# A recurrent step that forms r's argument in front of the softmax sum's reciprocal, and applies half the reciprocal as the scale column of r's tanh

**Profile.** How to read it: one execution, slowest core, us unless ns; L and a number is a source line. 1 busy time by engine, 2 the same in 40 slices (tenths; PEclk the granted TensorE clock), 3 DMA queues, 4 the chain that set the end, 5 groups by cost and what they waited for, 6 DMA issues and landing times. The chain is left out here.

```text
span 2821.0 us, 137474 instructions
## 1 busy us (share of the span) xinstructions
PE 2447.3 (87%) x57364; PEld 1663.9 (59%) x57364; DVE 1887.3 (67%) x7210; ACT 1567.0 (56%) x5258; POOL 1002.9 (36%) x2005
## 2 busy tenths in 40 slices
PE   6999999988988999798999897998879777666669
PEld 4666666666555555565555565666656545444449
DVE  4666666775553777677677677777767766776553
ACT  4777777643453666576666575666657443333322
POOL 2000000042110676466677465566636311001026
PEclk9999999999999999999999999999999999999989
DMA  4000000000012000011100010100001000000013
GB/s 155 5 5 5 5 8 5 2 12 5 14 37 72 24 19 15 11 43 31 27 17 15 14 44 23 27 11 14 8 7 43 6 20 7 6 7 7 6 49 88
DMA packets 51898, 64.80 MB, mean 23 GB/s; under 512 B 7432, under 2 KB 36560, under 8 KB 51152
## 3 DMA queue, kind: packets, MB, share of 16 engines
q1 hardware_dynamic: 47184, 50.32, 5.9%
q0 software_dynamic: 4096, 5.67, 1.0%
HBM read 46.38 MB, written 9.60 MB: 20 GB/s over the span
## 5 line engine op out<-in xcount | busy, mean ns | idle before, releaser
L2330 POOL TENSOR_TENSOR gru_terms<-gru_states,gru_signs 128x8 f32<-128x8 f32 x512 | 104.3, 204 | 687.6 <-DVE gru_states L2614 687.1
L2068 PE MATMUL gru_ps_sr<-score_w,gru_states 128*32 128x78 f32 x4096 | 175.1, 243 | 183.3 <-DVE gru_states L2614 173.7
L2248 ACT ACTIVATE gru_p_t<-gru_ps_tc,gru_negmax 128x12 f32<-128x12 f32 x512 | 138.9, 271 | 338.6 <-DVE gru_negmax L2583 322.0
L2251 ACT ACTIVATE gru_th_r<-gru_pre_r 128x32 f32<-128x32 f32 x512 | 119.2, 233 | 303.5 <-DVE gru_pre_r L2596 303.4
L2304 POOL TENSOR_SCALAR bg_probs<-bg_probs,bg_arsum 128x256 f32<-128x256 f32 (+2 forms) x192 | 240.9, 1255 | 86.4 <-DVE gru_c_in L2603 80.4
L1818 PE MATMUL gru_ps_tc<-ctx_gate_w,gru_p_t 128*4 128x64 f32 x12288 | 267.8, 219 | 2.0 <-issue 1.9
L1818 PE MATMUL gru_ps_sr<-ctx_gate_w,gru_p_t 128*4 128x34 f32 x12288 | 189.4, 194 | 78.7 <-ACT gru_p_t L2248 76.3
L2068 PEld LDWEIGHTS gru_ps_sr<-score_w,gru_states 128*32 128x32 f32 x4096 | 81.0, 107 | 292.2 <-DVE gru_states L2614 273.9
L313 ACT ACTIVATE self_probs<-self_sc,self_negmax 128x512 f32<-128x512 f32 x256 | 176.7, 698 | 112.1 <-DVE self_negmax L351 112.1
L1818 PEld LDWEIGHTS gru_ps_sr<-ctx_gate_w,gru_p_t 128*4 128x4 f32 x12288 | 120.1, 86 | 196.9 <-ACT gru_p_t L2248 179.9
L351 DVE TENSOR_REDUCE self_negmax<-self_sc 128x1 f32<-128x512 f32 x256 | 158.9, 683 | 109.4 <-PE self_sc L236 109.4
(11 more groups left out here) (433 smaller groups left out, 6510.0 us busy)
## 6 DMA issues: line engine op xcount, KB each, us to landing
bg_w<-in_moe_w SPq DMA_DIRECT2D x48, 256.0 KB, 3.2
bg_wa<-in_wqkv SPq DMA_DIRECT2D x24, 192.0 KB, 2.4
moe_w<-in_moe_w SPq DMA_DIRECT2D x16, 256.0 KB, 2.9
best_w_sb<-in_ec_w SPq DMA_DIRECT2D x16, 256.0 KB
x_products<-late SPq DMA_DIRECT2D x16, 240.0 KB, 2.4
late<-x_products SPq DMA_DIRECT2D x240, 16.0 KB
pair_w<-in_wqkv SPq DMA_DIRECT2D x16, 192.0 KB, 2.4
cross_scratch<-ctab_raw SPq DMA_DIRECT2D x16, 154.0 KB
```

The lines of the kernel that those rows point to most:

```text
L2068: last = pe.matmul(ps_s[32 * b:32 * b + 32, :], state(t)[:, b:b + 1].broadcast_to([P, 32]), score_w[:, b, 0:CTX + 1], start=True, stop=Tru ...
L2248: act.activation(p_t[:], ps_t, ACT.Exp, bias=negmax[:, 0:1]).then_inc(s_exp, 1)
L2251: act.activation(th_r[:, 1:64:2], pre_r[:], ACT.Tanh, scale=0.5).then_inc(s_thr, 1)
```

**Timings so far.**

| | us |
|---|---|
| time, median of 3 runs | 2823.57 (2823.46 to 2825.21) |
| the profiled execution's own time | 2822.87 |
| its span | 2821.0 |
| granted TensorE clock, mean of the span | 0.988 |
| PE busy | 2447.3 (87%) |
| DVE busy | 1887.3 (67%) |
| ACT busy | 1567.0 (56%) |
| POOL busy | 1002.9 (36%) |
| scan c_in (L2603), first and last start | 910.7 and 2706.2 |

**Task.**

```python
def step(h, x_t):
    proj = h @ W
    score = jnp.einsum('bsh,bh->bs', enc_hiddens, proj)
    attn = jax.nn.softmax(score, axis=-1)
    context = jnp.einsum('bs,bsh->bh', attn, enc_hiddens)
    inp = jnp.concatenate([x_t, context], axis=-1)
    gx = inp @ kernel + bias
    gh = h @ recurrent_kernel
    xz, xr, xh = (gx[:, :Hd], gx[:, Hd:2 * Hd], gx[:, 2 * Hd:])
    hz, hr, hh = (gh[:, :Hd], gh[:, Hd:2 * Hd], gh[:, 2 * Hd:])
    z = jax.nn.sigmoid(xz + hz)
    r = jax.nn.sigmoid(xr + hr)
    cand = jnp.tanh(xh + r * hh)
    h_new = z * h + (1.0 - z) * cand
    return (h_new, h_new)
```

**Change tried.** r's argument is formed as `own * total + product`, the whole of it times the softmax sum, before the reciprocal. The tanh of r then takes half the reciprocal as its scale, a column of 128x1, in place of the constant 0.5. For this the second of the two columns of ones in the gate table becomes 2, so that the one reciprocal over two elements gives 1/total and 1/(2 total).

```diff
@@ take_table, ahead of the recurrence
-                dve.tensor_copy(by_chunk[:, :, 32:GATE_C], key.rearrange("p (a b) -> p a b", a=1).broadcast_to([P, 4, 2]))
+                every_chunk = key.rearrange("p (a b) -> p a b", a=1).broadcast_to([P, 4, 1])
+                dve.tensor_copy(by_chunk[:, :, 32:33], every_chunk)
+                dve.tensor_scalar(by_chunk[:, :, 33:GATE_C], every_chunk, 2.0, None, ALU.mult)
@@ recurrence
-        negmax, rtotal = sb("negmax", 1), sb("rtotal", 1)
+        negmax, rtotal = sb("negmax", 1), sb("rtotal", 2)
@@ ScalarE, each step
                 after_exp(t)
+                act.wait_ge(s_rt, t + 1)
                 act.wait_ge(s_prer, t + 1)
-                act.activation(th_r[:, 1:64:2], pre_r[:], ACT.Tanh, scale=0.5).then_inc(s_thr, 1)
+                act.activation(th_r[:, 1:64:2], pre_r[:], ACT.Tanh, scale=rtotal[:, 1:2]).then_inc(s_thr, 1)
@@ VectorE, each step
                 dve.wait_ge(s_rmm, t + 1)
-                dve.reciprocal(rtotal[:], ps_total).then_inc(s_rt, 1)
+                dve.wait_ge(s_own, t + 1)
+                dve.scalar_tensor_tensor(out=pre_r[:], in0=own[:, 0:64:2], scalar=ps_total, in1=ps_r[:, 0:32],
+                                         op0=ALU.mult, op1=ALU.add).then_inc(s_prer, 1)
+                dve.reciprocal(rtotal[:], ps_r[:, 32:GATE_C]).then_inc(s_rt, 1)
                 dve.wait_ge(s_rt, t + 1)
-                dve.wait_ge(s_own, t + 1)
-                dve.scalar_tensor_tensor(out=pre_r[:], in0=ps_r[:, 0:32], scalar=rtotal[:, 0:1], in1=own[:, 0:64:2],
-                                         op0=ALU.mult, op1=ALU.add).then_inc(s_prer, 1)
                 dve.wait_ge(s_czmm, t + 1)
                 dve.scalar_tensor_tensor(out=c_and_z, in0=ps_cz, scalar=rtotal[:, 0:1], in1=own[:, 64:192:2],
                                          op0=ALU.mult, op1=ALU.add).then_inc(s_precz, 1)
```

**After the run.** Change in run time: +0.68%.

| | before | after |
|---|---|---|
| time, median, us | 2823.52 (2822.61 to 2825.21) | 2844.68 (2839.24 to 2844.76) |
| ratio | | 1.0068, 95% interval 1.0056 to 1.0081 |
| span of the profiled execution, us | 2821.0 | 2842.9 |
| first and last start of the scan c_in, us | 910.7 and 2706.2 | 914.6 and 2726.2 |

The change costs 21 us. Of the 21.9 us between the two spans, 3.9 lie ahead of the first scan, 16.1 in the 511 steps between first and last scan (1795.5 before, 1811.6 after), 1.9 behind them. The scan named here forms the argument of the candidate; the c and z arguments are the one VectorE operation (gru_own<-gru_ps_tc in the rows) that scales and adds what the candidate and z need.

What follows compares the result with a forecast made beforehand. Each of 512 serial steps was taken as latency-bound between VectorE and ScalarE. A 5 us gain left after the column and a 5 us loss in 46 steps cancelled; 5 us for PSUM leaned to 2828 us, range 2808 to 2850.

Steps and rivals of the forecast that it cites:

- the price of a scalar read from PSUM: In r's argument: its scalar now comes from PSUM, unpriced; 10 ns on the chain in 512 steps is 5 us.
- r's argument first shortens the way to the scan by 0.08 us: Between r's products and the scan: th_r ends at 0.61, scan starts near 0.67; 0.08 us a step, at most 41 us.
- the column makes r's tanh 84 ns longer and eats the gain: In r's tanh: 84 ns more for the scale column, scan at 0.74 against 0.75; gain left 0.01 us a step, 5 us.
- the c and z arguments follow at 0.37, as now: Behind the reciprocal, which ends at 0.34: the c and z arguments start at 0.37, unchanged, and end at 0.64.
- in 46 steps VectorE comes late from own: At the chain's start: pre_r, now first, waits for own's end; scan roughly 0.1 us later in 46 steps, 5 us in all.

**Why the prediction of slightly slower had the right side, and where its steps failed.**

The prediction was 2828 us, with slower as the likeliest outcome; the kernel became 21 us slower, 2844.68. The side was right by luck. The prediction's terms summed to no change, and it leaned to slower for the price of a scalar read from PSUM, which did not show; the mechanism at work was not among its terms.

**The main cause.** In each step the scan that forms the candidate's argument starts 0.03 us later, because the c and z arguments (the VectorE operation that scales and adds what the candidate and z need) now stand behind two waits, and the wait written second costs 0.07 us more than one written first. The times below count from the first VectorE operation behind TensorE's products for r, as medians of 512 steps. In the kernel before, the c and z arguments stood behind one wait, for TensorE's products; r's argument in front of them had taken the wait for the reciprocal. With r's argument ahead of the reciprocal, that wait moved to them, and the products' wait became the second of two. They start at 0.396 instead of 0.371, end at 0.680 instead of 0.647, and the scan starts at 0.783 instead of 0.753. In 480 of the 512 steps the scan's shift is under 0.1 us, and these sum to 15.1 us; the trace has 16.1 us more between first and last scan.

Four kernels that differ in the order of operations and of waits show the rule. In the first two r's tanh takes the constant 0.5, so that r's argument is left undivided by the softmax sum. The products end at 0.26 in all of them; their signal releases the arguments 0.07 behind that end as first wait and 0.14 as second. The reciprocal's does so 0.03 behind its end as first and 0.10 as second. The later of the two decides:

| kernel | reciprocal ends | products let start | reciprocal lets start | c and z arguments start |
|---|---|---|---|---|
| reciprocal first, constant scale: wait for reciprocal, then products | 0.171 | 0.40 | 0.20 | 0.397 |
| the same, waits exchanged | 0.171 | 0.33 | 0.27 | 0.328 |
| the changed kernel: wait for reciprocal, then products | 0.333 | 0.40 | 0.37 | 0.396 |
| the same, waits exchanged | 0.332 | 0.33 | 0.44 | 0.436 |

Exchanging just the two waits took 20.6 us off the first pair's time (2839.03 to 2816.81 us, each against the kernel before on its own chip) and added 16.3 us to the changed kernel's (2844.68 to 2861.93). Of the 0.07 us, 0.04 had no room to show in the changed kernel: before, one wait would have allowed 0.33, but the arguments could not start before 0.37, 0.17 behind r's argument. No run takes a wait out of the changed kernel, so the share of the second wait in its loss is worked out from this table.

The traces show the second wait as an instruction. The records of VectorE hold 4158 EVENT_SEMAPHORE instructions against 3646 in the kernel before, those of ScalarE 2148 against 1636, 512 more each, as r's tanh also got a second wait. The header of the page agrees: 138501 instructions against 137474, 1027 more, of which the three more table writes make 3. In the changed kernel the one for the products' wait starts at 0.330, and the c and z arguments 0.066 behind it. The Trainium skill, page Perfetto Trace Analysis, section Identifying Dependency Chains, says that instructions which wait on several engines may have separate semaphore instructions put in front of them; the count agrees.

**Step: r's argument first shortens the way to the scan by 0.08 us; without the column the scan would start at 0.67.** This step failed. It took the scan to start 0.03 us behind the end of the c and z arguments. It starts 0.10 us behind, as their signal is the scan's second wait; r's tanh is its first. In the kernel before the two were a tie: r's tanh ended at 0.720 and allowed 0.753, the c and z arguments ended at 0.647 and allowed 0.751, so that the tanh looked like the one that decides. An earlier tanh alone could therefore gain nothing: with the constant 0.5 put back in the changed kernel, its tanh ended at 0.60 instead of 0.69, the scan still started at 0.784, and the kernel still took 2842.07 us. With that kernel's two waits in front of the scan exchanged, the scan started at 0.715, 0.035 behind the c and z arguments' end, and the time was 2823.82 us.

**Step: the column makes r's tanh 84 ns longer and eats the gain.** The size was nearly right: 323 ns against 233, 90 ns. The Trainium skill, page ScalarE: Activation LUTs, section What ACT_TABLE_LOAD costs, gives about 93 ns for each such pointer operand, and the traces agree. It is also dear where the tanh decides: alone in the kernel before, the column moved the scan from 0.753 to 0.844 and cost 36 us (1.32%). But in the changed kernel the tanh is not what releases the scan, so the column cost nothing that shows there, and there was no gain for it to eat.

**Step: the c and z arguments follow at 0.37, as now.** It failed by 0.025 us, and that, with 0.008 us by which they take longer (284 ns against 276), makes the 0.03 us that a step loses. The prediction had no price for a second wait and put their start right behind the reciprocal's end. With the reciprocal first and done at 0.17, they still started at 0.40.

**Step: in 46 steps VectorE comes late from own (the operation that takes up the parts of x and h) and loses 0.1 us, 5 us in all.** The direction was right and the product half of the forecast. In 14 steps of the kernel before the reciprocal started less than 0.35 us behind own's start; in these the chain's first operation now starts later behind own, by 2.6 us summed. The 46 steps in which no wait for TensorE was recorded were too many: in most of them VectorE was not late enough for it to matter.

**Step: reading the scalar from PSUM may cost 10 ns a step, 5 us in all.** Nothing showed: r's argument takes 252 ns on average, 251 before, and the next operation starts 0.17 us behind it in both kernels. On this term alone the prediction had leaned to slower.

**What stays open.** Ahead of the first scan 3.9 us were lost. 0.95 of them are one load of the tanh table in the first step, which now begins behind the reciprocal. Most of the other 2.9 does not come with the code: with the two waits exchanged and the same code ahead of the recurrence, the changed kernel had its first scan at 911.9 us instead of 914.6 (910.7 before). The 1.9 us behind the recurrence no run isolates. In 12 steps of the changed kernel, against one before, the scan starts 0.07 or 0.35 us later than the two rules allow, 2.8 us in all; no run explains them.

**What to carry to other kernels.**

Where small operations pass results to and fro in less than a microsecond, the order of two waits in front of one operation matters: add to each signal's time what its place costs (here 0.07 us more in the second place), and choose the order whose later sum is the earlier. In all cases here that meant the signal that comes last written first. The order alone was worth 20.6 us in one place, where 0.07 us in 512 steps would be 36 and the rest of the steps took 15 back, and the wrong order cost 16.3 us in the changed kernel. When an operation is moved, look at which instruction inherits its waits. Before putting down a gap to the input that ended last, look in the trace for the few steps in which one of the two inputs was clearly late, and read from them how far behind each the reader starts.

**What the runs showed of the hardware that was not expected.**

- A VectorE operation with two waits starts 0.03 to 0.04 us behind the signalling operation's end when the wait written first decides, and 0.10 us when the second does. That held for signals of ScalarE (0.033 as first wait), of VectorE itself (0.035 against 0.104) and, measured from the modelled end of the products, of TensorE (0.07 against 0.14). In each of the nine traces the scan started within 0.01 us of what this gives in at least 499 of 512 steps.
- The wait written second is an EVENT_SEMAPHORE instruction of its own in front of the operation, 21 ns long, and where it decides the operation starts 0.065 us behind its start.
- ScalarE shows the same in r's tanh: 0.034 us behind the end of r's argument with a single wait, 0.094 behind it where that is the second wait (the kernel with the reciprocal first).
- Two VectorE operations that don't depend on each other start 0.09 us apart when the first is the reciprocal of 2 elements (0.17 long), and 0.17 apart when the first is r's argument (0.25 long).
- A reciprocal of two elements takes as long as one of one within 4 ns (164 and 160 ns, both behind r's argument).
